# A mixer bank, a fourth work bank and the product of step size and input in SBUF

### What is the reference?

```python
# feed-forward, added with a factor 0.5, before and after the mixer
for e in range(8):
    h = gelu(xf @ W1[e] + b1[e])            # 128 -> 512
    out = out + cw[:, e:e+1] * (h @ W2[e] + b2[e])
out = layernorm(out) * gamma + beta
# mixer
dt = softplus(dt_low @ dt_proj_w + dt_bias)
def step(h, inp):                           # over the 1024 tokens
    u_t, dt_t, B_t, C_t = inp
    h = exp(dt_t[:, :, None] * A) * h + dt_t[:, :, None] * B_t[:, None, :] * u_t[:, :, None]
    return h, einsum('bdn,bn->bd', h, C_t)
y = (y + D_param * x) * silu(z)
return y @ out_proj_w
```

### What was edited?

PSUM is dealt out anew: four `work` banks, `bank` for the feed-forward's own turns and logits, `mbank` for all of the mixer's turns and projections, two of `drive`. `dtu` moves to SBUF, and `decay` has 12 tiles where it had 14. The loads are put in another order, with a semaphore for each expert's W2 in place of one for all; the set-up of the mixer's weights on VectorE moves from before slot 0 into it (step 46). The very last pair has part of its GpSimd work on VectorE, and the last affine and store are halved between GpSimd and VectorE. The scratch for the gates has a slot of its own for each of the nine slots. ScalarE makes decays no further ahead than the twelve tiles allow. All tables are set anew; two of them are shown.

```diff
-WB = 3
+WB = 4
-DEC = 14
+DEC = 12
-PAIR_TICKS = {1: (10, 13, 14, 15),
-              2: (0, 1, 5, 6, 6, 6, 7, 8, 9, 9, 11, 12, 14, 15),
-              3: (1, 1, 2, 2, 5, 5, 6, 6, 6, 7, 8, 9, 9, 12, 13, 14),
-              4: (1, 1, 4, 4, 4, 8, 8, 9, 10, 10, 13, 13, 13),
-              5: (1, 2, 3, 6, 6, 8, 9, 10, 12, 12, 13, 13, 14, 15, 15),
-              6: (3, 3, 5, 5, 9, 10, 12, 13, 14),
-              7: (2, 3, 6, 7, 8, 11, 12, 15)}
+PAIR_TICKS = {1: (14,),
+              2: (0, 1, 1, 5, 5, 6, 6, 6, 7, 8, 8, 10, 11, 12, 14, 14),
+              3: (0, 1, 1, 2, 2, 3, 4, 4, 6, 7, 7, 8, 10, 10, 12, 13, 15),
+              4: (0, 0, 4, 4, 5, 7, 7, 9, 10, 10, 10, 12, 13, 15),
+              5: (1, 2, 5, 7, 9, 10, 11, 12, 12, 12, 14, 14, 15),
+              6: (0, 2, 5, 5, 7, 9, 10, 14, 14),
+              7: (2, 3, 3, 5, 6, 9, 12, 13, 14)}
-AFTER_AT = {0: (2, (62, 62)),
-            1: (3, (60, 57)),
-            2: (5, (15, 14)),
-            3: (6, (43, 56))}
+AFTER_AT = {0: (2, (63, 63)),
+            1: (4, (1, 3)),
+            2: (5, (13, 11)),
+            3: (6, (60, 58))}
...
+        dtu = sb("dtu", [P, H, UT])
-        dtu = [ctx.enter_context(nc.psum_tensor(f"dtu{i}", [P, UT], F32)) for i in range(H)]
+        mbank = ctx.enter_context(nc.psum_tensor("mbank", [P, UT], F32))
-        ld_w2 = sem("ld_w2")
+        ld_w2 = [sem(f"ld_w2_{e}") for e in range(E)]
...
+            load_w1((0, 1, 2, 3))
+            load_w2((0, 1))
+            load_w1((4, 5, 6, 7))
+            load_w2((2, 3))
+            def load_rest():
+                load_w2((4, 5, 6, 7))
...
-                    last = v.tensor_tensor(dtu[h][:, 0:w], dt[:, u % 2, h, 0:w], u_sb[:, h, 0:w], ALU.mult)
+                    last = v.tensor_tensor(dtu[:, h, 0:w], dt[:, u % 2, h, 0:w], u_sb[:, h, 0:w], ALU.mult)
-                v.tensor_tensor(a1, dtu[1][:, 0:w], bc[:, q % BCR, 0, 0:w], ALU.mult).then_inc(driven1, 1)
+                v.tensor_tensor(a1, dtu[:, 1, 0:w], bc[:, q % BCR, 0, 0:w], ALU.mult).then_inc(driven1, 1)
-                v.tensor_tensor(a0, dtu[0][:, 0:w], bc[:, q % BCR, 0, 0:w], ALU.mult).then_inc(driven0, 1)
+                v.tensor_tensor(a0, dtu[:, 0, 0:w], bc[:, q % BCR, 0, 0:w], ALU.mult).then_inc(driven0, 1)
+                if q == NQ - 1:
+                    v.tensor_tensor(seen_p[:, 0:w], state[:, q % 2, 0:w], bc[:, q % BCR, 1, 0:w], ALU.mult).then_inc(seen_p_made, 1)
...
+            def last_affine():
...
-                    if k < K and t % 4 >= 2:
-                        decays_to(ahead)
+                    if k < K and t % TURN >= RE:
+                        decays_to(min(ahead, pairs_before(TICKS * k + t) + DEC // H))
...
-                        if k == 0 and step == 4 * M:
+                        if k == 0 and step == SETUP_AT:
...
+            def mbank_use(reader, value):
+                wait(pe, m_read[0], m_read[1])
+                m_read[:] = reader, value
```

More of the change, by code:

```diff
@@ L1 @@
 from contextlib import ExitStack
+from functools import lru_cache
 import concourse.bass as bass
@@ L16 @@
 EPS_GATE = 1e-8
-WB = 3
+WB = 4
 FIRST_NORMS = 6
 TAKEN = -3.0e38
-DEC = 14
+DEC = 12
 BCR = 4
+RE = 2
+SPREAD_AT = (2, 9, 11)
 LN2 = 0.6931471805599453
@@ L38 @@
 TICKS = 16
-PAIR_TICKS = {1: (10, 13, 14, 15),
[6 rows of a table removed]
+PAIR_TICKS = {1: (14,),
[6 rows of a table added]
 GAP = {0: 0, 7: 1, 8: 0}
 PRE = ("norm", "rstd", "apply", "turn", "x_hi", "split", "logits", "top", "exp", "rest", "turn_cw", "cw_copy", "spread")
-PRE_AT = {1: (40, 40, 43, 45, 46, 51, 53, 57, 59, 59, 61, 63, 60),
[5 rows of a table removed]
-OUT = ("turn_out", "norm", "rstd", "apply", "affine")
[L59 to L67, removed]
+PRE_AT = {1: (0, (46, 40, 45, 41, 48, 56, 55, 59, 55, 64, 66, 64, 62)),
[5 rows of a table added]
+SETUP_AT = 46
+OUT = ("turn_out", "norm", "rstd", "apply", "affine")
+OUT_AT = {0: (4, 10, 2, 10, 6),
+          1: (8, 8, 11, 9, 11),
+          2: (0, 2, 1, 1, 10),
+          3: (12, 5, 5, 10, 16),
+          4: (9, 5, 7, 10, 18),
+          5: (0, 5, 17, 20, 25),
+          6: (3, 14, 15, 20, 34),
+          7: (3, 0, 9, 11, 33),
+          8: (11, 15, 3, 11, 18)}
 FRONT = ("stats", "rstd", "apply", "turn", "xm_hi", "xm_lo", "in0", "x0", "in1", "x1", "in2", "z0", "in3", "z1",
          "x_proj", "low", "dt0", "dtr0", "dt1", "dtr1", "sp", "mix")
-FRONT_AT = {0: (1, (17, 21, 21, 23, 23, 17, 25, 23, 26, 24, 26, 24, 26, 26, 26, 27, 28, 28, 33, 32, 36, 39)),
[4 rows of a table removed]
-AFTER = ("proj", "m_add")
-AFTER_AT = {0: (2, (62, 62)),
-            1: (3, (60, 57)),
-            2: (5, (15, 14)),
-            3: (6, (43, 56))}
[L83 to L91, removed]
+FRONT_AT = {0: (1, (16, 19, 20, 22, 22, 16, 24, 23, 25, 25, 27, 25, 27, 27, 28, 31, 31, 32, 35, 34, 38, 44)),
[4 rows of a table added]
+AFTER = ("proj", "m_add")
+AFTER_AT = {0: (2, (63, 63)),
+            1: (4, (1, 3)),
+            2: (5, (13, 11)),
+            3: (6, (60, 58))}
+GATE_AT = {0: (18, 18),
+           1: (16, 16),
+           2: (11, 14),
+           3: (11, 13),
+           4: (10, 10),
+           5: (13, 13),
+           6: (12, 16),
+           7: (20, 20),
+           8: (1, 14)}
 def wait(eng, sem, value):
@@ L114, in macaron @@
     ROWS = NB1 + 3 * H + E
-    QUARTER = 2 * M + 2
-    USES = E // 2 * QUARTER
+    ROUND_USES = RE * M + RE
+    USES = E // RE * ROUND_USES
+    TURN = 2 * RE
     ADDS = E - 1
@@ L157, in macaron @@
     AT = sorted(TICKS * k + t for k, ts in PAIR_TICKS.items() for t in ts)
+    @lru_cache(None)
     def pairs_before(tick):
@@ L175, in macaron @@
     FRONT_STEPS = placed(FRONT_AT, FRONT)
-    PRE_STEPS = placed({i: (i - 1, steps) for i, steps in PRE_AT.items()}, PRE)
+    PRE_STEPS = placed(PRE_AT, PRE)
     OUT_STEPS = placed({i: (i + 1, steps) for i, steps in OUT_AT.items()}, OUT)
@@ L192, in gates_at @@
     def gates_at(k, step):
-        return [2 * j + i for j in range(E // 2) for i in (0, 1) if STEPS // (E // 2) * j + GATE_AT[k][i] == step]
+        return [RE * j + i for j in range(E // RE) for i in range(RE) if TURN * M * j + GATE_AT[k][i] == step]
     def w1_use(k, e, m):
-        return USES * k + QUARTER * (e // 2) + e % 2 * M + m
+        return USES * k + ROUND_USES * (e // RE) + e % RE * M + m
     def w2_use(k, e):
-        return USES * k + QUARTER * (e // 2) + 2 * M + e % 2
+        return USES * k + ROUND_USES * (e // RE) + RE * M + e % RE
     with ExitStack() as ctx:
@@ L237, in macaron @@
         xs = sb("xs", [P, NT, D])
-        hid = sb("hid", [P, 2 * M, UT])
+        hid = sb("hid", [P, RE * M, UT])
         cwB = sb("cwB", [P, 2, 2, UT])
@@ L348, in macaron @@
         ffn_added = sem("ffn_added")
+        affine_v = sem("affine_v")
+        ffn_added_v = sem("ffn_added_v")
         stored = sem("stored")
@@ L410, in _ @@
             sp.dma_start(wg_in, Wg).then_inc(ld_vec, 16)
[L411 to L417, removed]
-                sp.dma_start(x_unit(u), unit_rows(hidden, u)).then_inc(ld_x[u], 16)
@@ L419, in _, with load_w1, load_w2 @@
-            sp.dma_start(xp_sb[:, :, :], xp_w.rearrange("(h p) n -> p h n", p=P)).then_inc(ld_mamba, 16)
-            sp.dma_start(dtw_sb[:, :], dt_w).then_inc(ld_mamba, 16)
-            sp.dma_start(wout_sb[:, :, :], out_w.rearrange("(h p) n -> p h n", p=P)).then_inc(ld_mamba, 16)
+            def load_w1(es):
+                for e in es:
+                    sp.dma_start(w1_in[e], W1[e]).then_inc(ld_w1[e], 16)
+            def load_w2(es):
+                for e in es:
+                    sp.dma_start(w2[:, e], W2[e].rearrange("(m p) d -> p m d", p=P)).then_inc(ld_w2[e], 16)
@@ new lines, in load_x @@
+            def load_x(u):
+                sp.dma_start(x_unit(u), unit_rows(hidden, u)).then_inc(ld_x[u], 16)
+            load_w1((0, 1, 2, 3))
[4 more added lines that the diff above has]
+                load_w2((4, 5, 6, 7))
+                for u in range(1, NU):
+                    load_x(u)
+                sp.dma_start(win_in, in_w).then_inc(ld_mamba, 16)
+                sp.dma_start(convw_in, conv_w.rearrange("(a c) k -> a (c k)", a=1).to_broadcast([P, DI * KC])).then_inc(ld_mamba, 16)
+                sp.dma_start(xp_sb[:, :, :], xp_w.rearrange("(h p) n -> p h n", p=P)).then_inc(ld_mamba, 16)
+                sp.dma_start(dtw_sb[:, :], dt_w).then_inc(ld_mamba, 16)
+                sp.dma_start(wout_sb[:, :, :], out_w.rearrange("(h p) n -> p h n", p=P)).then_inc(ld_mamba, 16)
@@ L423, in store_gates @@
             def store_gates(k):
                 sp.wait_ge(cwT_made, k + 1)
-                sp.dma_start(cw_dram[k % 2, :, 0:tokens(k)], cwT[:, 0:tokens(k)]).then_inc(cw_stored, 16)
-                sp.wait_ge(cw_stored, 16 * k + 16)
+                sp.dma_start(cw_dram[k, :, 0:tokens(k)], cwT[:, 0:tokens(k)]).then_inc(cw_stored, 16)
             def spread(k, j):
+                if j == 0:
+                    sp.wait_ge(cw_stored, 16 * k + 16)
                 wait(sp, gate_done, E * k + 2 * (j - 2) + 2)
```

(147 more changed lines are left out.)

11 lines of the change are left out of this document (7 added, 4 removed), and 18 rows, old and new, of tables (FRONT_AT, PRE_AT).

### What did one profiled run look like?

The page is one execution under the profiler, slowest core; times in us unless marked ns, Lnnn a source line. Parts: engine busy times, 40 slices in busy tenths (PEclk is TensorE's granted clock), DMA queues, the critical chain, the costliest instruction groups (busy, mean ns, idle before and its releaser), DMA issues.

```text
span 638.5 us, 7335 instructions
## 1 busy us (share of the span) xinstructions
PE 523.0 (82%) x1903; PEld 335.1 (52%) x1903; DVE 442.5 (69%) x921; ACT 460.9 (72%) x723; POOL 411.9 (65%) x491
## 2 busy tenths in 40 slices
PE   2599868988997898976978896968994899959991
PEld 1598657555554445634635554525662655646650
DVE  3833049497978479898799998999997598531011
ACT  1556698989895898877998897857984688345430
POOL 1064116696698455999867897786999389911424
PEclk9889978999998998997998996977998699959997
DMA  8711022435254243434334333543343045003010
GB/s 240 201 34 43 20 85 77 113 69 109 55 159 65 45 135 100 132 103 114 81 104 126 100 106 99 127 109 99 100 149 99 19 148 148 1 1 101 8 43 16
DMA packets 39863, 58.75 MB, mean 92 GB/s; under 512 B 3383, under 2 KB 22517, under 8 KB 39821
## 3 DMA queue, kind: packets, MB, share of 16 engines
q1 hardware_dynamic: 39260, 58.14, 33.7%
q10 hardware_dynamic: 560, 0.15, 0.1%
HBM read 56.84 MB, written 1.44 MB: 91 GB/s over the span
## 4 chain that ended last, share of the span: by engine, by line
PE 34%; ACT 23%; POOL 17%; DVE 13%; issue 9%; SPq 3%; DMA 1%; POOLq 0%; DVEq 0%; ACTq 0%
PE work L1108 13%; ACT decay L997 5%; ACT hid L882 5%; PE work L1072 4%; PE work L1074 4%; PE work L1073 4%; POOL y_acc L537 3%; POOL seen_p L522 3%; POOL y_acc L535 3%; DVE state L770 2%; DVE drive L775 2%; ACT L997 2%; ACT L882 2%; PE bank L1165 2%; POOL acc L562 2%
## 5 line engine op out<-in xcount | busy, mean ns | idle before, releaser
L1108 PE MATMUL work<-hid,w 128*128 128x512 f32 (+1 forms) x576 | 239.0, 561 | 10.9 <-ACT hid L882 10.9
L882 ACT ACTIVATE hid<-work,cols 128x512 f32<-128x512 f32 (+1 forms) x288 | 176.0, 642 | 54.9 <-PE work L1074 52.8
L1108 PEld LDWEIGHTS work<-hid,w 128*128 128x128 f32 x576 | 110.6, 197 | 104.2 <-issue 79.1
L1072 PE MATMUL work<-x_hi,w_hi 128*128 128x512 f32 (+1 forms) x288 | 129.9, 451 | 28.1 <-ACT hid L882 15.9
L1073 PE MATMUL work<-x_lo,w_hi 128*128 128x512 f32 (+1 forms) x288 | 112.2, 389 | 0.0
L1074 PE MATMUL work<-x_hi,w_lo 128*128 128x512 f32 (+1 forms) x288 | 111.9, 388 | 0.0
L705 DVE SCALAR_TENSOR_TENSOR gated<-work,cols,cwB 128x512 f32<-128x512 f32 (+1 forms) x72 | 48.7, 686 | 88.9 <-PE work L1108 88.5
L562 POOL TENSOR_TENSOR acc<-acc,gated 128x512 f32<-128x512 f32 (+1 forms) x54 | 63.6, 1177 | 64.9 <-DVE gated L705 62.8
L522 POOL TENSOR_TENSOR seen_p<-state,bc 128x512 f32<-128x512 f32 (+1 forms) x80 | 84.9, 1062 | 21.2 <-DVE state L770 18.7
L997 ACT ACTIVATE decay<-dt,a_neg 128x512 f32<-128x512 f32 (+1 forms) x160 | 87.2, 624 | 2.7 <-DVE dt L738 2.4
L1072 PEld LDWEIGHTS work<-x_hi,w_hi 128*128 128x128 f32 x288 | 58.5, 203 | 58.1 <-ACT hid L882 25.8
(11 more groups left out here) (141 smaller groups left out, 665.7 us busy)
## 6 DMA issues: line engine op xcount, KB each, us to landing
bc<-bc_scratch SPq DMA_DIRECT2D x48, 512.0 KB, 5.0
cwB<-gate_scratch SPq DMA_DIRECT2D x28, 512.0 KB, 4.2
bc<-bc_scratch SPq DMA_DIRECT2D x32, 256.0 KB, 5.0
decay<-in_L_ffn_W SPq DMA_DIRECT2D x8, 256.0 KB, 4.6
w<-in_L_ffn_W SPq DMA_DIRECT2D x8, 256.0 KB, 5.7
cwB<-gate_scratch SPq DMA_DIRECT2D x8, 256.0 KB, 3.5
xs<-in_L_attn_hidden_states SPq DMA_DIRECT2D x3, 256.0 KB, 6.6
out<-xs SPq DMA_DIRECT2D x3, 256.0 KB, 2.4
```

The lines of the kernel that those rows point to most:

```text
L882: s.activation(hid[:, e % 2 * M + m, 0:w], work[use % WB][:, 0:w], ACT.Gelu, bias=b1_col[:, e * M + m:e * M + m + 1]).then_inc(gelu_done, 1)
L1072: t_.matmul(dst, hi_w, hi_x, start=True, stop=False)
L1108: last = t_.matmul(work[use % WB][:, 0:w], w2[:, e, m, :], hid[:, e % 2 * M + m, 0:w], start=m == 0, stop=m == M - 1)
```

### What were the times without the change?

| | |
|---|---|
| median of three runs | 641.8 us |
| the profiled execution, its time | 640.33 us |
| its span in the trace | 638.5 us |
| mean granted TensorE clock | 0.921 |
| TensorE matmul busy | 523.0 us (82%) |
| VectorE busy | 442.5 us (69%) |
| ScalarE busy | 460.9 us (72%) |
| GpSimd busy | 411.9 us (65%) |

### What happened to the run time?

The edit cost 7.0% of the run time.

The changed kernel takes 688.24 us (median of four runs, 687.17 to 689.56), the kernel before beside it 641.13 us: a ratio of 1.0702, 95% interval 1.0661 to 1.0743. It is 7% slower, by 47 us.

The account below looks back on a forecast made before the run. VectorE was taken to bound the middle (240 to 480 us), TensorE to have the larger share at the start and after the last scan. 20 us removed, 11 added: net 9 faster, from 641.8 to 633 us, range 608 to 660.

Parts of the forecast that it names:

- the middle of the run: From 240 to 480 us VectorE is busy 224.1 of 240 us; removing a TensorE wait there gains little.
- 11 us of longer drives on the path: Pairs' drive products reading two SBUF operands: 18.6 us added, 7.2 us to spare; 11 us counted on the path.
- 20 us of gains: Sum removed: about 9 us of waits before 100 us, 6 of bank waits to 512 us, about 5 at the end.
- +350 ns: Stretch of each new drive, placed between 690 ns from PSUM and the 1430 ns of the products into dtu.
- a sum for 53 drives only: Drives from 320 to 480 us: 53 at +350 ns add 18.6 us, and less before 320 us.
- one stretched operation of the kernel before: VectorE operation at 432.07 takes 2.09 us, y_acc beside it 2.24 against 1.27 before; read as both engines stretched.
- the 5 that I had counted for the end: At the end, halving three 1.3 us GpSimd operations (last affine) and sharing the last pair's GpSimd work saves about 5 us.
- where I had counted 6: From 100 to 512 us, bank waits of 11.2 and 6.0 us before W1; 6 us of them go away.
- The start: Up to 100 us, fourth bank, separate W2 loads and later mixer set-up remove about 9 of TensorE's 14.5 us waits.
- The other side as I had written it: Drives reach dtu's 1430 ns, 53 add 39 us, 32 beyond the spare: 12 us slower, 654 us; slower by over 0.5%: 0.33.

### Why was the prediction wrong?

**The main cause.** The change moved the product of step size and input from PSUM to SBUF, so that both drives of every pair read two SBUF operands beside GpSimd's additions. The kernel before, with twelve decay tiles to make room, took 646.6 us; with this move as well it took 688.8. The changed kernel took 688.2 us; with all but ten of its 160 drives reading PSUM again (and computing something else, for the time alone) it took 644.4. So 42 to 44 of the 47 us are this one move, in either order of the work.

**Right: the cause and the place.** The prediction said that the new drives would be stretched beside a busy GpSimd, and GpSimd with them, and that the middle of the run is VectorE's. All 160 drives together grew from 93.2 to 164.5 us, and VectorE stayed full from 240 to 480 us.

**The steps that failed.** The prediction set 11 us of longer drives on the path against 20 us of gains, so 9 us faster. The drives cost 42 to 44 us, and without them the rest of the change ends 2.5 us behind the kernel before.

**Wrong: the size of the stretch.** I put a drive between 690 ns and the 1430 ns of the products into dtu, at +350 ns, and gave a sum for 53 drives only. Measured over the run, the first drive of a pair averages 1044 ns and the second 1454 at 128x512: +354 and +764. I had taken one stretched operation of the kernel before for a stretch of some middling size on both engines; the two engines take turns. In a steady run of pairs the first drive gets through in 0.69 us, the addition that GpSimd starts 0.16 us later waits for it, and the second drive, in 1.76 us, waits out most of that addition. The 256-token units, for which I gave no figure, add 499 - 423 = 76 and 894 - 423 = 471 ns to the two drives of a pair: 32 x 0.547 = 17.5 us, beside 48 x 1.118 = 53.7 us of the large ones.

The turns could have been read before. In the kernel before, the addition at 430.84 us that took 2.24 us was not stretched by VectorE's operation at 432.07, beside which I set it, but waited for the one in front of that:

```profile
430.36 1.60 DVE L732 SCALAR_TENSOR_TENSOR sp_b<-sp_b,sp_r 128x1024 f32<-128x1024 f32 x1 [0.18 <-ACT sp_b L981]
```

It ended at 431.96 us, the addition 1.12 us later at 433.08, and VectorE's operation from 432.07 another 1.08 us later at 434.16: each waited for the other engine's instruction to end.

**Wrong: the share on the path.** I counted 11 us on the path, because pairs are moved to earlier, emptier stretches. The diff does not show such a move: of the 79 pairs that the tables place, 4, 18, 34, 47, 62, 71 and 79 were placed by the ends of slots 1 to 7, and now 1, 17, 34, 48, 61, 70 and 79 are. Nor is there that much room: with dtu moved to SBUF in the old order, VectorE worked 65.7 us more up to the last pair and only 25.1 us of it found idle time. In the changed kernel VectorE is busy 54.0 of 64 us from 112 to 176 us already (before 49.1), and the first drive starts at 99.2 us where it was 88.4.

**Wrong: the gain of 20 us.** With the drives reading PSUM the changed kernel took 644.4 us and the kernel before, beside it, 641.8; the ten drives that still read SBUF explain at most some 5 us of the missing 22. In the traces of these two, from the start to the first drive it is 100.3 us (before 88.4), from the first drive's start to the last pair's 452.8 (457.0), from there to the end 89.0 (93.1). The last term is 4.1 us of the 5 that I had counted for the end. The fourth bank is worth some 6.7 us over the whole run (651.1 us with three of them), and the middle became 4.2 us shorter, where I had counted 6. The start failed: TensorE's waits for banks and for `hid` before 100 us fell from 14.5 to 9.2 us, but GpSimd's last addition of slot 0's output starts at 61.7 us, before at 61.2, so none of it arrives there; the first unit's step size is added up on VectorE at 90.6 us (before 86.9), and the new table places the first pair at tick 14 of slot 1 where it was at tick 10. And the change has a price that I did not count: twelve decay tiles in place of fourteen cost the kernel before about 4.8 us (646.6 against 641.8). How much each of the new tables, the new loads and the mixer's own bank gives or costs stays open; they were not run singly.

**The other side as I had written it** (654 us) had the right cause, with 53 of the 160 drives in it, and still subtracted the 20 us.

### What carries over to other kernels?

Where VectorE and GpSimd work at once, count VectorE's instructions with two SBUF inputs: one operand in PSUM kept a 128x512 product at 690 ns, and two in SBUF made it 1044 ns (the first of a pair) and 1454 ns (the second) on average here, and GpSimd's addition longer too. Two PSUM banks freed this way cost 42 us, and the fourth bank for TensorE gave back about 7. When two engines take turns, price the wait by the other engine's whole instruction and by who starts first, not by a mean of stretched and free ones.

### What did the runs show of the hardware that was not expected?

- Of two equal drives in a row the second is the dear one: 499 and 894 ns at 128x256, 1044 and 1454 ns at 128x512 (423 and 690 undisturbed). Which one pays goes by who starts first: 34 of the 48 second drives at 128x512 took 1.75 to 1.79 us and the other 14 took 0.69, while the first ones lie anywhere from 0.67 to 1.81. Where GpSimd is idle, both take 0.69 us from SBUF too.
- The scans, which have decay in SBUF and the drive in PSUM, stayed at 1268 ns beside the same additions (1271 before).
- Two decay tiles fewer of fourteen cost 0.64% (0.31 to 0.97), though ScalarE's decays had only 2.7 us of idle time ahead of them before. Why stays open.
- TensorE's same 1903 matmuls are busy 540.0 us where they were 523.0, at a mean granted clock of 0.894 against 0.921. With dtu in SBUF in the old order it was 542.5 us at 0.897: in both, TensorE waits more for VectorE and is granted a lower clock. The lost time does not follow the clock: of the executions with dtu in SBUF in the old order, one at 0.909 took 688.1 us and one at 0.896 took 688.0.
